# Mixture-of-experts kernel: weights of the first experts split under the last shared unit, totals and first zero rows moved up, ScalarE's unit loop turned by one

### What is the reference?

```python
x = x + _L0_gnn_ref(_layernorm(x), ...)
# _L0_ffn_ref, on the layernorm of the new x:
shared = gelu(x @ W1s + b1s) @ W2s + b2s
rw = jax.nn.softmax(x @ Wr, axis=-1)
topw, topi = jax.lax.top_k(rw, K)                      # K = 2 of E = 8
topw = topw / jnp.sum(topw, axis=-1, keepdims=True)
mask = jnp.sum(jax.nn.one_hot(topi, E) * topw[..., None], axis=-2)
h = gelu(jnp.einsum('bsd,edf->bsef', x, W1p) + b1p)
priv = jnp.einsum('bsef,efd->bsed', h, W2p) + b2p
routed = jnp.einsum('bsed,bse->bsd', priv, mask)
# result: x + shared + routed
```

### Which lines change?

In the merged stage ScalarE and VectorE split the down weights of experts 0 and 1 after the last unit but one, into the buffers that the routed stage uses. The matmul of the totals stands ahead of the last down product, VectorE's closing chain (loop bounds, places of the zero rows) ahead of the last unit's sum, and GpSimd writes the zero rows of expert 0 in the merged stage. The last shared up product is computed over the full width of 256 columns; the columns behind the first 128 are not used.

In the routed stage the weights of expert e+2 are split after the last unit of expert e instead of at the start of expert e+1. ScalarE's loop begins with the weighting of the unit before (a first, empty one is added) and ends with the gelu. Semaphore counts follow, and TensorE waits for the down weights just ahead of the down product.

```diff
@@ -1001,6 +1001,9 @@
         XRING, RRING = 5, 3
         TOK, PICK, WLOW, WGAP = D, D + 1, D + 2, D + 3
         s_rin = [sem(f"expert_raw_in{k}") for k in range(2)]
+        s_zr0 = sem("first_tail_zeroed")
+        mid = Region(at_t, at_t_end)
+        w2r = mid.tile("w2_parts", [P, 2, 2, KF, D], f32r)
 
         with ExitStack() as c:
             merged, msem = stage("merged")
@@ -1182,6 +1185,9 @@
                             for k in range(KD):
                                 last = pe.transpose(bank[2][:, k * UT + j * P:k * UT + (j + 1) * P], rows[:, v2 % RRING, j, k * P:(k + 1) * P], ident[:, :])
                         last.then_inc(s_t, 1)
+                    if v3 == NU - 1:
+                        pe.wait_ge(s_both, NU + 1)
+                        pe.matmul(lg_ps[:, 0:NE], ones[:, :], accb[:, 1, 0, :], start=True, stop=True).then_inc(s_tot, 1)
                     if live(v3):
                         sh.down(pe, v3, w2, wide(v3))
                     if live(n):
@@ -1212,9 +1218,7 @@
                                   start=False, stop=True).then_inc(s_pos, 1)
                         if v2 == 0:
                             pe.wait_ge(s_low, 2)
-                        sh.up(pe, v2, w1, wide(v2))
-                pe.wait_ge(s_both, NU + 1)
-                pe.matmul(lg_ps[:, 0:NE], ones[:, :], accb[:, 1, 0, :], start=True, stop=True).then_inc(s_tot, 1)
+                        sh.up(pe, v2, w1)
 
             @block.scalar
             def _(act):
@@ -1280,6 +1284,11 @@
                         if v2 == 0:
                             act.wait_ge(s_const, 2)
                         sh.gelu(act, v2, NE, wide(v2))
+                    if n == NU:
+                        act.wait_ge(s_sp, 2 * NB)
+                        for e in range(2):
+                            act.wait_ge(s_rin[e], 32)
+                            act.activation(w2r[:, e, UPPER, :, :], raws[e][1][:, :, :], ACT.Copy).then_inc(s_w2u, 1)
 
             @block.vector
             def _(v):
@@ -1320,6 +1329,31 @@
                     if t >= 8:
                         v.wait_ge(s_zr, t - 7)
                     v.tensor_tensor(z0[group(t), place_of(t)], folded[group(t), place_of(t)], disQ[group(t), t // 8, place_of(t)], ALU.mult).then_inc(s_zs, 1)
+                def close_counts():
+                    v.wait_ge(s_tot, 1)
+                    v.tensor_scalar(jcol[:, :], toki[:, NB:NB + 2], float(-NP), None, ALU.add)
...
+                    v.tensor_copy(zidx[:, :, :], tail[:, :, :]).then_inc(s_tail, 1)
                 for n in range(NU + 3):
                     v1, v2, v3 = n - 1, n - 2, n - 3
                     if live(v1) and 2 * n - 1 < NB:
@@ -1338,6 +1372,8 @@
                         v.tensor_tensor(o, o, b2s_t[:, :].unsqueeze(1).broadcast_to([P, w, D]), ALU.add).then_inc(s_bb, 1)
                     if live(n):
                         scale(2 * n)
+                    if v3 == NU - 1:
+                        close_counts()
                     if live(v3):
                         v.wait_ge(s_bb, v3 + 1)
                         v.wait_ge(sh.s_y, v3 + 1)
@@ -1417,30 +1453,10 @@
                             v.tensor_tensor(w_[:, LOWER, :, :], raws[0][k][:, :, :], w_[:, UPPER, :, :].bitcast(f32), ALU.subtract).then_inc(s_low, 1)
                     if live(v2):
                         sh.rests(v, v2, wide(v2))
-                v.wait_ge(s_tot, 1)
...
-                link(v.tensor_tensor(tail[:, :, :], tail[:, :, :], by_tail(cnt[:, :]), ALU.mult))
-                link(v.tensor_tensor(tail[:, :, :], tail[:, :, :], by_tail(tot[:, :]), ALU.add))
-                link(v.tensor_tensor(tail[:, :, :], tail[:, :, :], place, ALU.add))
-                link(v.tensor_copy(zidx[:, :, :], tail[:, :, :]))
+                    if n == NU:
+                        for e in range(2):
+                            v.wait_ge(s_w2u, e + 1)
+                            v.tensor_tensor(w2r[:, e, LOWER, :, :], raws[e][1][:, :, :], w2r[:, e, UPPER, :, :].bitcast(f32), ALU.subtract).then_inc(s_w2l, 1)
 
             @block.gpsimd
             def _(pool):
@@ -1462,6 +1478,10 @@
                             for k in range(2):
                                 pool.indirect_dma_start(out=x_dram, out_offset=bass.IndirectOffsetOnAxis(ap=idx[0:m, v2 % RRING, k, j:j + 1], axis=0),
                                                         in_=rows[0:m, v2 % RRING, j, :], in_offset=None).then_inc(s_sc[v2 % RRING], 16)
+                pool.wait_ge(s_tail, 1)
+                for h in range(2):
+                    pool.indirect_dma_start(out=x_dram, out_offset=bass.IndirectOffsetOnAxis(ap=zidx[:, h, 0:1], axis=0),
+                                            in_=zrow[:, h, :], in_offset=None).then_inc(s_zr0, 16)
                 for k in range(RRING):
                     pool.wait_ge(s_sc[k], sum(32 * len(tiles(v)) for v in range(k, NU, RRING)))
 
             h_parts = low.tile("h_parts_routed", [P, 2, KF, UT], f32r)
-            mid = Region(at_t, at_t_end)
-            w2 = mid.tile("w2_parts", [P, 2, 2, KF, D], f32r)
+            w2 = w2r
             gelu_out = mid.tile("gelu_out_routed", [P, KF, UT])
             x_parts = mid.tile("x_parts_routed", [P, 2, KD, UT], f32r)
             xin = mid.tile("xin", [P, 2, DX])
@@ -1499,18 +1518,18 @@
             def _(pool):
                 def bias(e):
                     pool.dma_start(b2t[:, e % 2, :], b2p[e].rearrange("(o d) -> o d", o=1).broadcast_to([P, D])).then_inc(s_b2[e % 2], 16)
-                for e in range(NE):
+                for e in range(1, NE):
                     for h in range(2):
                         pool.indirect_dma_start(out=x_dram, out_offset=bass.IndirectOffsetOnAxis(ap=zidx[:, h, e:e + 1], axis=0),
                                                 in_=zrow[:, h, :], in_offset=None).then_inc(s_zr[e], 16)
-                    if e == 0:
+                    if e == 1:
                         bias(0)
                 pool.sem_inc(s_done, 1)
                 first = 0
                 for e in range(NE):
                     end = expert_end(pool, e)
                     if e + 2 < NE:
-                        pool.wait_ge(s_low[(e + 1) % 2], 2 * ((e + 1) // 2 + 1))
+                        pool.wait_ge(s_low[e % 2], 2 * (e // 2 + 1))
                         load_raw(pool, w1p[e + 2], w2p[e + 2], e % 2, s_rmore)
                     if e + 1 < NE:
                         if e >= 1:
@@ -1518,7 +1537,7 @@
                             pool.sem_inc(s_mark, 1)
                         bias(e + 1)
                     with nc.gpsimd.Fori(first, end) as u:
-                        pool.wait_ge(s_ys, u + 1)
+                        pool.wait_ge(s_ys, u + 2)
                         pool.sem_inc(s_mark, 1)
                         for h in range(2):
                             pool.indirect_dma_start(out=acc_dram, out_offset=bass.IndirectOffsetOnAxis(ap=meta[:, h, 0:1].bitcast(u32), axis=0),
@@ -1535,7 +1554,7 @@
                 for e in range(NE):
                     end = expert_end(sp, e)
                     off = sp.value_load(offs[0:1, e:e + 1], min_val=0, max_val=(NE - 1) * CAP)
-                    sp.wait_ge(s_zr[e], 32)
+                    sp.wait_ge(s_zr[e] if e else s_zr0, 32)
                     with nc.sync.Fori(first, end) as u:
                         sp.wait_ge(s_t, u + 1)
                         sp.wait_ge(s_nm, u + 1)
@@ -1567,49 +1586,55 @@
                 for e in range(NE):
                     s = e % 2
                     end = expert_end(pe, e)
-                    pe.wait_ge(s_low[s], 2 * (e // 2 + 1))
+                    pe.wait_ge(s_low[s], 2 * (e // 2) + (2 if e < 2 else 1))
                     with nc.tensor.Fori(first, end) as u:
                         un.up(pe, u, w1[:, s, :, :, :])
                         transposes(u + 1)
+                        pe.wait_ge(s_low[s], 2 * (e // 2) + 2)
                         un.down(pe, u, w2[:, s, :, :, :])
                     first = end
 
             @block.scalar
             def _(act):
-                def upper(e, done):
-                    if e < 2:
-                        act.wait_ge(s_rin[e], 32)
-                    else:
-                        act.wait_ge(s_rmore, 32 * (e - 1))
+                def upper(e):
                     act.activation(w1[:, e % 2, UPPER, :, :], raws[e % 2][0][:, :, :], ACT.Copy).then_inc(s_up[e % 2], 1)
-                    if done is not None:
-                        act.wait_ge(un.s_y, done)
-                    act.activation(w2[:, e % 2, UPPER, :, :], raws[e % 2][1][:, :, :], ACT.Copy).then_inc(s_up[e % 2], 1)
-                upper(0, None)
+
+                def weighted(u):
+
+                    act.wait_ge(un.s_yd, u + 1)
+                    act.wait_ge(s_w, u + 1)
+                    for h in range(2):
+                        last = act.activation(ysb[:, h, :], ysum[:, h, :], ACT.Copy, scale=wcur[:, h:h + 1])
```

(59 more changed lines are left out.)

### What does the profiler show before the change?

One profiled execution on the slowest core, in us unless ns is written; L12 is line 12 of the kernel. 1 busy time (PEld: TensorE's weight loads), 2 busy tenths in 40 slices (PEclk: granted clock), 3 DMA queues, 4 the chain that ended last, 5 costly groups with the idle time before them and its releaser, 6 DMA issues. The chain is left out here.

```text
span 2189.7 us, 59507 instructions
## 1 busy us (share of the span) xinstructions
PE 1950.5 (89%) x25363; PEld 1862.2 (85%) x25363; DVE 1359.9 (62%) x2715; ACT 1027.5 (47%) x1938; POOL 361.9 (17%) x322
## 2 busy tenths in 40 slices
PE   1487999999999995599999999986999999999994
PEld 1376999999999995499999999986999999999994
DVE  6856999999999992244444444444444445454442
ACT  2664555555555551243433434334554555555552
POOL 4100000000000000011212212125222332232221
PEclk9998999999999998799999999978999999999997
DMA  8134555555555557999898888514223332332225
GB/s 266 38 119 149 237 237 237 237 237 237 237 237 237 237 244 248 375 399 359 339 336 324 332 323 336 214 39 114 43 43 85 79 83 47 78 82 44 43 46 139
DMA packets 108554, 423.58 MB, mean 193 GB/s; under 512 B 23497, under 2 KB 80345, under 8 KB 89309
## 3 DMA queue, kind: packets, MB, share of 16 engines
q1 hardware_dynamic: 80797, 372.01, 44.1%
q0 software_dynamic: 26432, 47.57, 10.0%
q10 hardware_dynamic: 1120, 0.97, 0.2%
HBM read 222.52 MB, written 204.38 MB: 195 GB/s over the span
## 5 line engine op out<-in xcount | busy, mean ns | idle before, releaser
L772 ACT ACTIVATE adj<-psum,evict_scale 128x784 f32<-128x784 f32 x392 | 338.0, 912 | 323.5 <-PE psum L819 323.0
L819 PE MATMUL psum<-key_weight,eq_low 128*128 128x98 f16 x6272 | 344.8, 213 | 20.5 <-DVE key_weight L683 20.4
L819 PEld LDWEIGHTS psum<-key_weight,eq_low 128*128 128x128 f16 x6272 | 317.6, 99 | 49.7 <-issue 24.3
L683 DVE TENSOR_TENSOR key_weight<-eq_high,weights 128x3136 f16<-128x3136 f16 x196 | 350.1, 1786 | 0.0
L971 PE MATMUL psum<-w_parts,h_parts_routed 128*128 128x256 f32 x2544 | 325.3, 289 | 15.6 <-DVE h_parts_routed L989 15.6
L971 PEld LDWEIGHTS psum<-w_parts,h_parts_routed 128*128 128x128 f32 x2544 | 315.6, 196 | 17.0 <-DVE h_parts_routed L989 17.0
L960 PE MATMUL psum<-x_parts_routed,w_parts 128*128 128x256 f32 x2544 | 316.3, 285 | 2.7 <-DVE x_parts_routed L1616 2.7
L851 PE MATMUL psum<-adj,g 128*64 128x128 f32 x4802 | 314.4, 277 | 0.0
L960 PEld LDWEIGHTS psum<-x_parts_routed,w_parts 128*128 128x128 f32 x2544 | 311.2, 193 | 3.3 <-DVE x_parts_routed L1616 3.3
L851 PEld LDWEIGHTS psum<-adj,g 128*64 128x64 f32 x4802 | 279.2, 138 | 6.2
L989 DVE TENSOR_TENSOR h_parts_routed<-gelu_out_routed,h_parts_routed 128x512 fp32r<-128x512 f32 x212 | 146.3, 693 | 217.9 <-ACT h_parts_routed L983 217.8
(11 more groups left out here) (282 smaller groups left out, 1907.5 us busy)
## 6 DMA issues: line engine op xcount, KB each, us to landing
adjacency<-adj SPq DMA_DIRECT2D x49, 3136.0 KB, 10.7
adj<-adjacency SPq DMA_DIRECT2D x49, 1600.0 KB, 10.2
adj<-adjacency SPq DMA_DIRECT2D x49, 1536.0 KB, 7.2
xin<-expert_rows SPq DMA_DIRECT2D x54, 260.0 KB
x<-in_x_dram SPq DMA_DIRECT2D x24, 256.0 KB, 10.5
result_sums<-x SPq DMA_DIRECT2D x24, 256.0 KB, 3.1
raw_up<-in_L_ffn_W1p_dram POOLq DMA_DIRECT2D x6, 1024.0 KB, 5.5
raw_down<-in_L_ffn_W2p_dram POOLq DMA_DIRECT2D x6, 1024.0 KB, 8.5
```

The source lines that it names most:

```text
L683: v.tensor_tensor(KW[b][:, :, :, :, :], eqhi[b][:, :, :, :].unsqueeze(1).broadcast_to([P, 4, g8, NB, 2]), w, ALU.mult).then_inc(s_key, 1)
L772: act.activation(o, sums_of.rearrange("p b (k h) -> p h b k", h=NB), ACT.Copy, scale=evs[:, :]).then_inc(s_ev, 1)
L819: last = pe.matmul(o, eqlo[b][:, q, :, r], KW[b][:, 2 * w:2 * w + 2, q, :, r], start=(w == 0), stop=(w == 1))
```

### What were the times without the change?

| | |
|---|---|
| time, median of 3 runs | 2190.05 us (2187.74 to 2192.66) |
| profiled execution | 2191.47 us, span 2189.7 us |
| TensorE matmul busy | 1950.5 us, 89% of the span |
| VectorE busy | 1359.9 us, 62% |
| ScalarE busy | 1027.5 us, 47% |
| GpSimd busy | 361.9 us, 17% |
| routed up product (L960), 2544 matmuls | 316.3 us |
| routed down product (L971), 2544 matmuls | 325.3 us |
| TensorE's granted clock, mean | 0.964 of full speed |

### What was predicted before the run?

TensorE was taken to bound the kernel where the change acts, broken only at changes of expert and layer. Savings of 23 - 3 + 2 = 22 us gave 2168 us; predicted 2167, 8 in 10 between 2160 and 2176.

### Did it help?

New time over old: 0.9948, so faster.

| | before | after |
|---|---|---|
| time, median | 2190.28 us | 2179.48 us |
| ratio after / before | | 0.9948, 95% interval 0.9936 to 0.9959 |
| profiled span | 2189.7 us | 2177.2 us |
| routed down product, busy and wait ahead of it | 325.3 + 15.6 us | 317.5 + 0 us |
| routed up product, busy and wait ahead of it | 316.3 + 2.7 us | 317.9 + 8.2 us |

The change makes the kernel 0.52% faster, 10.8 us, about half of the 23 us that were forecast and outside the stated range of 2160 to 2176 us. The last two rows of the table cut the end of the kernel in two. From the last wide shared up product to the first routed one the span grew from 48.0 to 53.9 us (+5.9); from there to the end it shrank from 693.2 to 675.7 us (-17.5). What lies ahead is 0.9 us shorter, in code that the change does not touch, so that the two profiled executions differ by 12.5 us.

The account below looks back on a forecast made before the run.

Parts of the forecast that it names:

- the first term: Changes of expert: six 2.6 us waits of TensorE and five 1.5 us lengthenings of the down product go, 23 us saved.
- the second: Changes of expert: ScalarE's down split before the weighting delays GpSimd's add and the marks, 0.5 us each, 3 us given back.
- the third: Change of layer: 4.8 and 1.1 us saved, against about 4 us of push from VectorE's chain, net 2 us saved.
- five in six: Changes of expert: the down product's lengthening by 1.5 us was counted at five of six.
- 6 forecast: Change of layer: first routed up product needs about 6 us instead of 10.8 after ScalarE's first split, 4.8 us saved.
- 8.18 forecast: Last shared up product, made 256 wide, takes 8.18 us instead of 9.28 at width 128, 1.1 us saved.
- about 4 forecast for these and the totals: VectorE's chain around the last old unit: two 2.3 us splits and the totals push the change of layer about 4 us.
- A tail 8 us longer: Strongest way to the other side: old layer's tail grows 8 us, with late inputs at changes of expert, giving 2195 us.

### Why was the prediction wrong?

The forecast was 22 us less, by three terms: 23 us saved at the changes of expert, 3 us given back there, 2 us saved at the change of layer; of the 2168 us that this gives it took 2167. The kernel became 10.8 us faster (2190.28 to 2179.48, ratio 0.9948). The direction and the first term were right; the second was too small by half, and the third had the wrong sign. In the traces the routed products and all behind them became 17.5 us shorter and the change of layer 5.9 us longer. The main cause of the shortfall is a drain of GpSimd at the end of the merged stage: it takes 8.5 us, and the change moved it behind everything else.

**Why it is faster: the split behind the old expert's last unit, with ScalarE's loop turned.** With the routed stage's reordering alone the kernel took 2174.0 us against 2192.5 on the same chip (ratio 0.9914). Before, the down product waited 2.6 us at each of six changes of expert because VectorE was still splitting weights, and all down products were busy for 325.3 us. After, the wait is zero and they are busy for 317.5 us: 15.6 + 7.8 = 23.4 us, against 23 forecast. The new place of the splits is not enough by itself: with the splits there but the weighting of the output ahead of them, as in the old loop, the waits were back at 15.1 us and the ratio at 1.0010. The turned loop with the splits at their old place was not run.

**The lengthening of the down product is the clock.** Before, at one change of expert cut into stretches (us, busy of each engine with instructions, granted clock, DMA share, GB/s):

```profile
1639.30:1640.61 1.31, 0.00 (x1) 0.00 (x1) 1.31 (x3) 1.28 (x4) 0.00 (x0) 1.00 0.75 88
1640.61:1642.50 1.89, 1.89 (x11) 1.89 (x12) 1.24 (x2) 1.83 (x5) 0.00 (x0) 0.70 0.07 9
1642.50:1644.50 2.00, 2.00 (x12) 2.00 (x11) 1.66 (x7) 0.27 (x1) 1.97 (x3) 0.50 0.45 41
1644.50:1648.10 3.60, 3.60 (x31) 3.60 (x31) 0.70 (x3) 0.00 (x0) 0.31 (x1) 0.96 0.93 362
```

TensorE idles in the first stretch, at full granted clock. Here the clock falls to half, 1.2 GHz of 2.4, when the down product is under way again: 12 matmuls in 2 us, against 31 in 3.6 us once it is back. All five lengthened products (7.43 to 7.52 us) have some 3 us at 0.50. At four of them the clock was still 1.00 at the end of the wait; at the fifth it had begun to fall in the wait's last 1.3 us (0.93, 1715.35 to 1716.65). At the sixth change it stayed at 1.00 and the product took 6.02 us. With the loop not turned five of six products behind a like wait took 6.0 us. So this part of a saving is less certain than the wait itself, and that the trace of the kernel before shows five in six, as the forecast assumed, is in part luck.

**First missed step: the give-back at the changes of expert, 3 us forecast, 5.9 us measured.** The mechanism was the one named: ScalarE splits the down weights (1.9 us) before it weights the old unit's output, so GpSimd's add, and the marks that VectorE waits for, come late. The size was off in two ways. The sum counted one late unit of 0.5 us for each change, and the trace shows ten waits at six changes, 4.7 us at the first unit and 1.2 us at the one behind, which is still late at four of them. (A further 0.7 us of waiting stands inside the first expert, where the kernel before waited 1.2 us.) And GpSimd's first add now begins under VectorE's second split and takes 3.09 us, where the one behind it takes 1.57. The Trainium skill, page "SBUF — State Buffer", section "Who interferes with whom", says that a VectorE instruction with two inputs in SBUF contends with a GpSimd instruction that reads SBUF; the split is such an instruction, and the 3.09 beside 1.57 us agree, though no run tells this apart from another effect of the overlap. The kernel before had this too, 2.84 to 2.93 us on the second add of each change. How the 5.9 us divide between the later weighting and this stretching was not tried; with the loop not turned none of them were left.

**Second missed step, and the larger: the change of layer, 2 us saved forecast, 5.9 us lost.** Most of what the sum counted was there: the first routed up product starts 7.5 us behind the routed stage's first instruction instead of 10.8 (6 forecast), the last shared up product takes 8.11 us instead of 9.28 (8.18 forecast), and two splits in VectorE's chain push that product back by 3.6 us (about 4 forecast for these and the totals). What failed is that this last term was taken for all that pushes the change of layer: it counted VectorE's chain alone and put the price of GpSimd arriving late at nothing. The merged stage ends with a drain of GpSimd that takes 8.5 us, counted from GpSimd's arrival there. Before, GpSimd had issued its last scatter 15.1 us ahead of the routed stage's first instruction and the scatter's last bytes moved 9.9 us ahead of it, so most of the drain lay beside other engines' work. The change gave GpSimd the first zero rows, which it can issue only when the totals are known, and so put the whole drain behind them: 9.5 us without an instruction, from 1484.45 to 1493.93. From the end of the last shared up product to the routed stage's first instruction it is 17.2 us instead of 10.4, so the parts are 3.6 - 1.2 + 6.8 - 3.3 = 5.9 us. A tail 8 us longer stood in the forecast as a way to be wrong, but without a mechanism.

That this is the drain, and not the zero rows, the bytes in flight or the new order of the other engines, four measurements show. In the last 7 us of the gap no byte moves. With GpSimd's drain left out of that block the gap was 1.0 us, the ratio 0.9902, and the change of layer 2.4 us shorter than in the kernel before, with the split weights, the totals and the zero rows all at their new places. With the zero rows taken back but GpSimd still waiting for the totals, the gap was again 9.5 us and the time 2179.8 us. And the old kernel, given nothing but one wait for the totals on GpSimd, took 7.0 us more (ratio 1.0029).

**The drain sets the start of the routed stage in the kernel before as well, as far as three traces tell.** The 2.6 us between VectorE's last instruction and the routed stage's first look like the cost of the barrier behind VectorE, but GpSimd's last scatter fits the start as well. Before the change:

```profile
1468.98 1.59 POOL L1463 DMA_INDIRECT expert_rows<-norm_rows,slot_of  x1 [0.30 <-issue]
...
1482.83 0.17 DVE L1443 CAST tail_slots<-tail_terms 128x16 uint32<-128x16 f32 x1
1485.64 1.91 ACT L1584 ACTIVATE w_parts<-raw_up 128x2048 fp32r<-128x2048 f32 x1 [9.28 <-PEq L171]
```

The same with the routed stage's reordering alone:

```profile
1467.70 1.67 POOL L1463 DMA_INDIRECT expert_rows<-norm_rows,slot_of  x1 [0.31 <-issue]
...
1481.55 0.17 DVE L1443 CAST tail_slots<-tail_terms 128x16 uint32<-128x16 f32 x1
1484.02 1.91 ACT L1581 ACTIVATE w_parts<-raw_up 128x2048 fp32r<-128x2048 f32 x1 [8.86 <-PEq L171]
```

A third kernel had the totals and the splits at their new places, the zero rows back in the routed stage and no wait of GpSimd for the totals. In all three GpSimd's last work is its scatter, and from the end of its issue to the first routed instruction it was 15.1, 14.7 and 14.9 us, while the distance from VectorE's last instruction went from 2.6 and 2.3 to 6.0 us. GpSimd waits for the scatters to land before it goes into its drain, and counted from there the distance is that of the drain: the last scatter bytes move just ahead of 1475.7, 1474.2 and 1480.0, and the stage starts 9.9, 9.8 and 9.9 us behind that, against the 9.5 us from GpSimd's last act to the stage's first instruction in the changed kernel. So, on this reading, moving the totals ahead of the last down product could save nothing by itself, and the two splits that push the last scatter back by 3.6 us push the routed stage with it. The old kernel without its drain was not run, so what VectorE alone would hold it back by stays open.

### What carries over to other kernels?

Each engine has an arrival time at the end of a stage, and the price of arriving late differs: an idle-looking engine that issues DMAs may need microseconds of its own there. Before work is moved into the tail of a stage, look in the traces for the distance from the engine's last act (for one that waits for DMAs, their landing) to the next stage's first instruction; where it is the same in kernels that differ otherwise, as the 9.5 to 9.9 us here, it is a price of that engine, and a late arrival pays all of it. When a split or a copy is moved between two dependent steps of another engine, follow the product of that step through every engine to its next use, and for more than one unit.

### What did the runs show of the hardware?

- GpSimd's drain at the end of the merged stage takes 8.5 us (9.5 us from its last act to the next stage with it, 1.0 us without). In the last 7 us of these 9.5 no byte moves, and it is as long when GpSimd's last act was a wait for an instruction of VectorE (9.5 us).
- An indirect add that GpSimd issues takes 1.55 us, and 2.8 to 3.1 us when it begins while VectorE is splitting weights, with two inputs in SBUF (all 18 such adds in three traces).
- At the end of five of six waits of 2.6 us the granted clock was still 1.00. At four of these five it fell to 0.50 for some 3 us when the matmuls had begun again; at the other it did not fall.
- The last shared up product, 48 fp32 matmuls, took 9.28 to 9.37 us with 128 columns (three traces) and 7.83 to 8.15 us with 256 (five traces). In the kernel before it began at a granted clock of 1.00 and ended at 0.50, mean 0.57; in the changed one it began at 0.50 and ended at 1.00, mean 0.70. The width was not changed alone.
